# Linear attention: the end of the layer norm on GpSimd instead of VectorE, with VectorE's next centring behind GpSimd's first pass

## What was changed

VectorE's `finish` goes. GpSimd now does, for each group: the addition of the bias to x, the power, `y_fin = y * rstd` into a buffer of its own, `y_fin * weight`, and `x + y_fin`. GpSimd's first pass, which is the last reader of `y_tok[:, 0]`, raises `y_taken`, and VectorE's `centre` of the next group waits for it. GpSimd's loop is written out (8 groups), and each of its operations that need the one before waits for it by a semaphore.

```diff
+            y_fin = sbl("y_fin", [P, TPG, C])
...
                 @block.gpsimd
...
-                    with pool.Fori(0, GROUPS) as g:
-                        xg = x_tok[:, bass.ds(g * TPG, TPG), :]
-                        nc.gpsimd.tensor_tensor(xg, xg, ln_rows[:, 2, :].unsqueeze(1).broadcast_to((P, TPG, C)),
-                                                ALU.add).then_inc(x_biased, 1)
...
+                    def finish(g):
+                        xg = x_tok[:, g * TPG:(g + 1) * TPG, :]
+                        c.link(nc.gpsimd.tensor_tensor(xg, xg, rows(2), ALU.add))
                         pool.wait_ge(y_var, g + 1)
                         nc.gpsimd.tensor_tensor(y_st[:, 3, :], y_st[:, 2, :],
                                                 neg_half[:, :].broadcast_to((P, TPG)), ALU.pow).then_inc(y_rstd, 1)
+                        pool.wait_ge(y_rstd, g + 1)
+                        nc.gpsimd.tensor_tensor(y_fin[:, :, :], y_tok[:, 0, :, :],
+                                                y_st[:, 3, :].unsqueeze(2).broadcast_to((P, TPG, C)),
+                                                ALU.mult).then_inc(y_taken, 1)
+                        pool.wait_ge(y_taken, g + 2)
+                        c.link(nc.gpsimd.tensor_tensor(y_fin[:, :, :], y_fin[:, :, :], rows(1), ALU.mult))
+                        c.link(nc.gpsimd.tensor_tensor(xg, xg, y_fin[:, :, :], ALU.add))
+
+                    pool.sem_inc(y_taken, 1)
+                    for g in range(GROUPS):
+                        finish(g)
...
                     def centre(g):
                         dve.wait_ge(y_ps, g + 1)
+                        dve.wait_ge(y_taken, g + 1)
...
-                    def finish(g):
-                        dve.wait_ge(y_rstd, g + 1)
-                        for t in range(TPG):
-                            last = nc.vector.scalar_tensor_tensor(y[:, t, :], y[:, t, :], y_st[:, 3, t:t + 1],
-                                                                  ln_rows[:, 1, :], ALU.mult, ALU.mult)
-                        c.link(last)
-                        dve.wait_ge(x_biased, g + 1)
-                        xg = x_tok[:, bass.ds(g * TPG, TPG), :]
-                        c.link(nc.vector.tensor_tensor(xg, xg, y, ALU.add))
...
-                        if not first:
-                            finish(g - 1)
...
-                    for part in (centre, variance, finish):
+                    for part in (centre, variance):
                         part(GROUPS - 1)
```

More of the change, by code:

```diff
@@ L527, in linear_attention @@
             y_st = sbl("y_st", [P, 4, TPG])
+            y_fin = sbl("y_fin", [P, TPG, C])
             mem_ps = sem("l0_mem_ps")
-            l0_setup, qvk_low, x_biased = sem("l0_setup"), sem("l0_qvk_low"), sem("l0_x_biased")
+            l0_setup, qvk_low, y_taken = sem("l0_setup"), sem("l0_qvk_low"), sem("l0_y_taken")
             QVK_HIGH, MEM_KV = 1, 2
@@ L679, in _, with rows @@
                 def _(pool):
+                    c = pool_chain.on(pool)
                     pool.wait_ge(loaded["l0"], want["l0"])
-                    with pool.Fori(0, GROUPS) as g:
-                        xg = x_tok[:, bass.ds(g * TPG, TPG), :]
-                        nc.gpsimd.tensor_tensor(xg, xg, ln_rows[:, 2, :].unsqueeze(1).broadcast_to((P, TPG, C)),
-                                                ALU.add).then_inc(x_biased, 1)
+                    def rows(r):
+                        return ln_rows[:, r, :].unsqueeze(1).broadcast_to((P, TPG, C))
+                    def finish(g):
+                        xg = x_tok[:, g * TPG:(g + 1) * TPG, :]
+                        c.link(nc.gpsimd.tensor_tensor(xg, xg, rows(2), ALU.add))
                         pool.wait_ge(y_var, g + 1)
@@ L790, in _ @@
                     with dve.Fori(1, GROUPS - 1) as g:
-                        c.loop(g, 11, start=1)
+                        c.loop(g, 9, start=1)
                         group(g)
```

## What the kernel has to compute

```python
def _L0_conv_ref(x, memory, W_qkv, W_out, b_out, ln_g, ln_b):
    ...
    q = jax.nn.softmax(to_heads(q), axis=2) * SCALE
    k = jax.nn.softmax(to_heads(k), axis=3)
    v = to_heads(v)
    context = jnp.einsum('bhdn,bhen->bhde', k, v)
    out = jnp.einsum('bhde,bhdn->bhen', context, q)
    ...
    y = jnp.einsum('oc,bcn->bon', W_out, out) + b_out[None, :, None]
    mean = jnp.mean(y, axis=1, keepdims=True)
    var = jnp.var(y, axis=1, keepdims=True)
    y = (y - mean) / jnp.sqrt(var + EPS) * ln_g[None, :, None] + ln_b[None, :, None]
    return y.reshape(b, c, h, w)
```

## Where the time went without the edit

| | before |
|---|---|
| time, median of 3 runs | 1105.27 us (1104.97 to 1107.36) |
| span of the profiled execution | 1104.3 us (no time of its own is kept beside the span) |
| mean granted TensorE clock | 0.873 |
| busy: PE, PEld, DVE, ACT, POOL | 864.2, 579.7, 735.0, 629.9, 285.6 us |
| linear attention, 44 to 117.5 us: VectorE's `finish`, L724 and L729 | 9.7 us (x32) and 3.4 us (x8) busy |
| the same stretch: VectorE idle before L724, released by GpSimd's L686 | 7.9 us |

### Its profile

The page is one execution under the profiler, slowest core; times in us unless marked ns, Lnnn a source line. Parts: engine busy times, 40 slices in busy tenths (PEclk is TensorE's granted clock), DMA queues, the critical chain, the costliest instruction groups (busy, mean ns, idle before and its releaser), DMA issues. The chain is left out here.

```text
span 1104.3 us, 21444 instructions
## 1 busy us (share of the span) xinstructions
PE 864.2 (78%) x6822; PEld 579.7 (52%) x6822; DVE 735.0 (67%) x1964; ACT 629.9 (57%) x1293; POOL 285.6 (26%) x313
## 2 busy tenths in 40 slices
PE   4877134999999916678888867996877999958597
PEld 2665112999999915556666643443443444425232
DVE  7677788664444446878888877887585445445775
ACT  5553300654444435588888845885655777746353
POOL 3012302777777714400000002112130010025100
PEclk9889555999999966579999987997797999989699
DMA  4000271330000020101111100000100000000000
GB/s 129 1 0 0 51 132 31 93 88 20 23 22 25 19 91 1 39 30 58 38 57 38 48 20 1 1 1 21 38 1 1 1 0 0 1 12 10 1 1 38
DMA packets 25270, 32.66 MB, mean 30 GB/s; under 512 B 11582, under 2 KB 14665, under 8 KB 24814
## 3 DMA queue, kind: packets, MB, share of 16 engines
q1 hardware_dynamic: 20206, 27.50, 8.8%
q0 software_dynamic: 4992, 4.22, 1.5%
HBM read 19.31 MB, written 4.91 MB: 22 GB/s over the span
## 5 line engine op out<-in xcount | busy, mean ns | idle before, releaser
L1798 DVE SCALAR_TENSOR_TENSOR routed_hid_stage<-ps,routed_act_stage 128x512 f32<-128x512 f32 (+1 forms) x117 | 70.6, 604 | 100.1 <-ACT routed_act_stage L1566 98.7
L1566 ACT ACTIVATE routed_act_stage<-ps 128x512 f32<-128x512 f32 x117 | 69.9, 598 | 87.2 <-PE ps L1871 86.0
L1881 PE MATMUL ps<-w_sb,routed_hid_stage 128*128 x936 | 117.6, 269 | 0.0
L1128 ACT ACTIVATE hid_stage<-ps,b_col_sb 128x512 f32<-128x512 f32 x192 | 116.0, 698 | 0.0
L1871 PE MATMUL ps<-routed_x_stage,w_sb 128*128 128x256 f16 x858 | 114.9, 276 | 0.8 <-ACT routed_x_stage L1574 0.8
L1881 PEld LDWEIGHTS ps<-w_sb,routed_hid_stage 128*128 128x128 f32 x936 | 113.6, 192 | 1.5
L412 POOL TENSOR_TENSOR st_sb<-st_sb,neg_half_sb 128x4 f32 (+1 forms) x32 | 37.5, 1173 | 252.8 <-DVE st_sb L407 252.8
L1622 POOL DMA_INDIRECT routed_got_stage<-expert_rows,take_stage x78 | 81.6, 1047 | 78.1 <-DVE give_stage L1773 54.6
L1079 PE MATMUL ps<-x_sb,w_sb 128*128 (+1 forms) x384 | 94.5, 388 | 2.8 <-ACT hid_stage L1128 2.8
L1093 PE MATMUL ps<-hid_stage,w_sb 128*64 128x512 f32 x384 | 93.5, 606 | 1.3 <-DVE gated_stage L1160 1.3
L1871 PEld LDWEIGHTS ps<-routed_x_stage,w_sb 128*128 x858 | 84.3, 104 | 9.4 <-issue 1.1
(11 more groups left out here) (404 smaller groups left out, 1861.9 us busy)
## 6 DMA issues: line engine op xcount, KB each, us to landing
w_stage_sb<-f_w SPq DMA_DIRECT2D x32, 176.0 KB
x_sb<-w_sb SPq DMA_DIRECT2D x16, 256.0 KB, 2.4
rt_sb<-vals_stage SPq DMA_DIRECT2D x16, 256.0 KB, 2.3
rel_bias_sb<-bias_bands SPq DMA_DIRECT2D x16, 128.0 KB
w_stage_sb<-f_w SPq DMA_DIRECT2D x14, 128.0 KB, 3.0
w_sb<-f_w SPq DMA_DIRECT2D x1, 1536.0 KB
routed_got_stage<-expert_rows,take_stage POOLq DMA_INDIRECT x78, 2.5
expert_out<-routed_rows_stage,give_stage POOLq DMA_INDIRECT x78, 2.2
```

What stands on the lines that cost most here:

```text
L1128: nc.scalar.activation(hid[:, n % RING, :], ps[:, n % BATCH, :], func, bias=b1_col[:, b:b + 1], scale=UNSCALE).then_inc(h_act, 1)
L1566: nc.scalar.activation(act_h[:, n, :], ps[:, H1 + (q + n) % 2, :], ACT.Silu, scale=UNSCALE).then_inc(h_act, 1)
L1798: last = nc.vector.scalar_tensor_tensor(hid[:, q % 2, n, 0:full], ps[:, H3 + (q + n) % 2, 0:full], UNSCALE, act_h[:, n, 0:full], ALU.mult, ...
L1881: last = nc.tensor.matmul(ps[:, Y + q % 2, h * C:(h + 1) * C], hid[:, q % 2, n, a * BLK + h * P:a * BLK + (h + 1) * P], w2[:, bass.ds(e * ...
```

## Expected

VectorE's order was taken to bound the group boundaries where the change acts. Gains of 5.6 and 1.2 us (6.8) less 2.4 for GpSimd holding up VectorE, end terms cancelling, gave 4.4 us, so 1100.9 us, range 1097.0 to 1105.0.

## Timing with the edit

The edit saved 0.57% of the run time.

The changed kernel takes 1099.28 us (median of 4 runs, 1095.53 to 1100.60) against 1105.25 us (4 runs): a ratio of 0.9943, 95% interval 0.9922 to 0.9965. It is faster by 6.0 us.

The account below looks back on a forecast made before the run.

Parts of the forecast that it names:

- The main cause: Boundaries between groups: VectorE's order bounds them; maxima start at 85.88 us though keys end at 84.37, behind power wait and finish.
- The gain at the boundaries: Next group's key maxima: without the finish they start 1.4 us earlier at 4 of 8 boundaries, 5.6 us gained.
- the four boundaries counted as TensorE's own: The other 4 of the 8 group boundaries, where TensorE's keys came last: nothing is gained there.
- The cost of GpSimd's passes beside VectorE: In the loop: GpSimd's three more passes per group hold up some VectorE operations, 0.4 us in six groups, 2.4 us lost.
- the way to a slower kernel: All three new passes, 2.2 us a group, hold VectorE up on its path: about 1110 us; chance of slower 0.06.
- The new wait: VectorE's centring waiting for GpSimd's first pass: does not bind in the loop, as centring comes two microseconds after the maxima.
- The last two groups: End of the loop: 1.2 us gained at one centring, 1.0 at the last; three serial GpSimd passes lose 1.1.
- the 1.2: Last group's centring of the group before it: no longer behind a finish, an estimated gain of 1.2 us.
- its two terms: Stage end: last centring 1.0 us earlier, against 1.1 lost as GpSimd's passes take 2.5 us where VectorE took 1.4.

## Afterwards

### Why the prediction was right, and where its sum was not

The forecast was 1100.9 us in a range of 1097 to 1105; 1099.28 us was measured. The main cause, which was forecast, is that VectorE's finish (scaling, weight, addition to x) left the boundary between two groups. Before, TensorE's keys for the next group were done 1.5 us before VectorE came to them. With the finish on GpSimd, the maxima start 0.04 us behind the keys, and the period of a group at full clock falls from 10.05 to 9.10 us. With the finish put back on VectorE behind its wait, into a buffer that nothing reads, and GpSimd's kept, the period was 10.84 us and the time 1114.25 us.

What was in the way was the wait for GpSimd's power (the variance to the -0.5) together with the work behind it. With only the wait put back, the linear attention from the third group's maxima to the next stage took 67.08 us against 67.10 without it: a wait that ends before the keys, with nothing behind it, is free. Before, it was not free. At one boundary VectorE was done with its other work at 82.61 us and idle for 0.94, the finish ended at 85.39, the maxima started at 85.88, and the keys had ended at 84.37. By an estimate from these rows, without the wait the maxima would still have come about 0.6 us behind the keys, so some 0.9 of the 1.5 us hung on the wait and 0.6 on the work. No run took the wait away and left the work.

**The gain at the boundaries.** The forecast gave 1.4 us to each of four boundaries where VectorE came after TensorE's keys. The size of one was right: with no GpSimd pass in the way the period was 8.59 us, 1.46 under 10.05. The number was low. Of the four boundaries counted as TensorE's own, three lie ahead of the first layer norm, but the fourth was TensorE's only because the granted clock had fallen to 1.2 GHz there (0.50 from 70 to 74 us); in a second trace of the kernel before, that boundary waited for VectorE like the others. So five periods of the loop gained. They took 50.3 us at full clock before (52.03 in the first trace, less the 1.69 that the fall added) and 44.96 after: 5.4 us gained.

**The cost of GpSimd's passes beside VectorE, 0.4 us in each of six groups, 2.4 us.** This was right in kind and nearly in size. One operation in each group is held: the second step of the key maxima, 128x2, takes 0.67 us instead of 0.16 beside GpSimd's addition, five times, 5 x 0.51 = 2.6 us. Four of the five are already within the 5.4 us, the fifth in the time behind the last maxima. That all of GpSimd's new passes hold VectorE up, 2.2 us a group, which the forecast had as the way to a slower kernel, did not come. With GpSimd's later passes moved behind that step and none left out, it took 0.16 us in every group and the linear attention came out 2.9 us shorter. The Trainium skill, "SBUF — State Buffer", section "Who interferes with whom", says that a VectorE instruction with two SBUF inputs contends with a GpSimd instruction that reads SBUF, that the ports they share are an exclusive lock, and that issue order decides who blocks. The trace agrees: GpSimd's pass started 0.08 us before the step, and the step ended 0.03 us behind the pass. Rewritten with one tensor and a per-partition scalar, the step was held as long (0.67 us); the page allows that for this operation in some modes, and no run here shows which mode it ran in.

**The new wait.** That VectorE's centring would not wait for GpSimd's first pass inside the loop was right: it waited only twice, 1.68 and 1.96 us, in the last two groups, where there are no maxima of a next group to fill the time.

**The last two groups.** The forecast had the seventh group's centring gain 1.2 us for the finish that no longer stands before it, the eighth's gain 1.0, and GpSimd's three serial passes at the end lose 1.1. The time from the last maxima to the seventh centring shrank by 0.8 us; with the held step out of the way it shrank by 1.3, so the 1.2 was right and the fifth hold took the rest. The time to the eighth centring shrank by 0.45 us instead of 1.0, since GpSimd also held up the seventh centring's last operation (0.87 us instead of 0.43). From the eighth centring to the next stage the change costs 1.8 us (7.24 against 5.46) instead of 1.1. Of that, 0.4 is the eighth centring's last operation, held in the same way. Another 0.35 is no pass at all: the next stage's first VectorE operation starts 0.90 us after GpSimd's last pass ends, and before it started 0.55 us after VectorE's own last operation; why is open. With the last group's finish on VectorE the stretch was 5.90 us.

Together, at full clock: 5.4 + 0.8 + 0.45 - 1.8 = 4.85 us, against the 4.4 of the forecast. That the two are so near is in part luck. Without the holds the boundaries gave 7.4 us where the forecast had 5.6, and the last group lost 1.3 us where the forecast had its two terms cancel. The 4.85 us repeat: three kernels with the changed loop (the changed one, the one with the small step rewritten, the one with the wait put back) took 67.08 to 67.10 us from the third maxima to the next stage, and the two traces of the kernel before took 73.65 and 72.26, of which the clock's fall in the loop is 1.7 and 0.3.

**What the sum did not have is TensorE's clock.** It works both ways, and the runs only bound it. In the loop, the granted clock from 44 to 104 us was 0.94 and 0.97 in the two traces of the kernel before and 1.00 in all five traces with a period of 9.1 us or less; TensorE stood idle for 1.85 us a group before the output mixing (11.1 us in six groups) and now for 1.1 (7.7 in seven). Ahead of the loop, in the first two groups, it went the other way: from 30 to 46 us the clock was 0.86 and 0.87 before, and 0.52 to 0.74 in the six traces of kernels with the finish on GpSimd, and the third maxima started 0.5 to 4.3 us later. Some of that is a later start of the first group (up to 1.7 us). Why the clock was lower there is open: GpSimd ran nothing in that stretch in any of them, and two traces of before are few. Behind the linear attention the same instructions took 980.0 to 986.8 us in eight traces, 982.4 and 986.8 for the kernel before alone.

So of the measured 6.0 us, the linear attention's own part is shown: 4.85 us at full clock. By the start of the next stage, with the later third maxima and the falls of the clock in it, it is 3.9 us in the two profiled executions, and 1.4 to 4.5 us between either trace of before and the three of the changed loop. The rest of the 6.0 us is not traced to a cause; single runs of the kernel before differ by more (1100.36 to 1108.43 us). The 10.6 us between the two profiled spans are not the change's size: 6.7 of them lie in code that it does not touch.

### What to carry to other kernels

Add up all that an engine does between the last event that another engine waits for and the next event that it waits for itself, its waits included, and compare the end with the moment when the other side is ready. Only what runs past that moment costs. A wait that ends earlier with nothing behind it was free here (67.08 us against 67.10); the same wait with 1.85 us of work behind it was part of a delay of 1.5 us. When work moves to GpSimd, look for VectorE operations on the path that would start inside a GpSimd pass; a 0.16 us operation lost 0.51 us in each group here, and a wait that moves the pass to a harmless place got it back. At the end of a stage there is nothing to overlap with, so the last group may stay on the faster engine: that brought the next stage 1.34 us nearer to the last centring.

### What the runs showed of the hardware

A VectorE operation on two elements per partition can be held for nearly the whole of a GpSimd pass (0.67 us beside one of 0.72), and writing it with one tensor did not help. The hold is lopsided: with the finish put back on VectorE beside GpSimd's passes, VectorE's four scalings took 1.71 us instead of 0.87 and its addition 0.83 instead of 0.42, while GpSimd's passes went from 0.72 to 0.78.

The same instructions behind the changed stage took from 980.0 to 986.8 us, with the granted clock falling at other times in each trace; one pair of traces cannot size a change of 5 us in a kernel of this length. Cutting each trace at the ends of the changed stage, and taking out the period in which the clock fell, did: 72.0 and 71.9 us in the two traces of the kernel before, 67.1 in the three with the changed loop.
